# Loading and transposing an expert's rows as three tiles of 96 in a mixture-of-experts kernel

### What does this kernel compute?

```python
def _L0_ffn_ref(x, gate_w, w1, w2, w3):
    xt = x.reshape(-1, D)                     # 1024 x 256
    scores = xt @ gate_w.T
    top_w, top_idx = jax.lax.top_k(scores, 2)
    top_w = jax.nn.softmax(top_w, axis=-1)
    combine = jnp.zeros((T, E)).at[jnp.arange(T)[:, None], top_idx].add(top_w)
    y = jnp.zeros_like(xt)
    for e in range(E):                        # E = 8, hidden width 704
        h = jax.nn.silu(xt @ w1[e].T) * (xt @ w3[e].T)
        y = y + combine[:, e:e + 1] * (h @ w2[e].T)
    return y.reshape(orig_shape)
...
x = x + jnp.tanh(g_xattn[0]) * attention(layernorm(x), ctx)
x = x + jnp.tanh(g_ffn[0]) * _L0_ffn_ref(layernorm(x), ...)
```

### What does the change do?

The 288 rows come in by one transfer instead of two, and they lie on 96 partitions in three tiles (row 96m + p on partition p of tile m). TensorE transposes three tiles of 96 rows for each half in place of 128, 128 and 32. The layout of `xT` is the same as before, so nothing behind it changes; the count of transposes (six) and of transposed rows (288 in each half) stays too. TensorE waits for one transfer's 16 counts in place of 32.

```diff
+THIRD = CAP // 3
...
             def load_rows(n, at):
 
                 arrive(sp, "xT_done", 1, n)
-                sp.dma_start(xg[:, 0:2, :], xs_dram[at(0, 2 * P)].rearrange("(m p) d -> p m d", p=P)).then_inc(S["xg_in"], 16)
-                sp.dma_start(xg[0:CAP - 2 * P, 2, :], xs_dram[at(2 * P, CAP - 2 * P)]).then_inc(S["xg_in"], 16)
+                sp.dma_start(xg[0:THIRD], xs_dram[at(0, CAP)].rearrange("(m p) d -> p m d", p=THIRD)).then_inc(S["xg_in"], 16)
...
             def turn_rows(n):
 
-                arrive(pe, "xg_in", 32, n, 32)
+                arrive(pe, "xg_in", 16, n, 16)
                 arrive(pe, "xTs_done", 1, n)
                 for k in range(2):
-                    for m, (at, many) in enumerate(SLOTS):
-                        ins = nc.tensor.transpose(ps_xk[k][:, at:at + many], xg[0:many, m, k * P:(k + 1) * P],
-                                                  ident[0:many, 0:many])
+                    for m in range(3):
+                        ins = nc.tensor.transpose(ps_xk[k][:, m * THIRD:(m + 1) * THIRD], xg[0:THIRD, m, k * P:(k + 1) * P],
+                                                  ident[0:THIRD, 0:THIRD])
                 ins.then_inc(S["xT_done"], 1)
```

### Where does the old version spend its time?

The page is one execution under the profiler, slowest core; times in us unless marked ns, Lnnn a source line. Parts: engine busy times, 40 slices in busy tenths (PEclk is TensorE's granted clock), DMA queues, the critical chain, the costliest instruction groups (busy, mean ns, idle before and its releaser), DMA issues. The chain is left out here.

```text
span 369.0 us, 6801 instructions
## 1 busy us (share of the span) xinstructions
PE 318.7 (86%) x2428; PEld 252.1 (68%) x2428; DVE 202.8 (55%) x572; ACT 144.8 (39%) x272; POOL 106.5 (29%) x177
## 2 busy tenths in 40 slices
PE   3568999999999999999743199999999999999980
PEld 2257787887777887876522167878788887878760
DVE  3858888888888888988435014232324232323220
ACT  2417777767677676765623001111111101010200
POOL 6010000404043150736664710404131313223130
PEclk9769999999999999999975569999999999999996
DMA  6457757645455454411271211213131313120215
GB/s 217 159 169 214 219 165 239 177 109 156 144 159 178 111 178 141 122 32 30 34 299 54 61 33 34 32 34 32 34 32 35 32 36 31 37 30 5 30 21 134
DMA packets 26137, 36.79 MB, mean 100 GB/s; under 512 B 7008, under 2 KB 21344, under 8 KB 26080
## 3 DMA queue, kind: packets, MB, share of 16 engines
q1 hardware_dynamic: 22128, 31.80, 29.3%
q0 software_dynamic: 3968, 4.48, 7.6%
HBM read 24.18 MB, written 9.00 MB: 90 GB/s over the span
## 5 line engine op out<-in xcount | busy, mean ns | idle before, releaser
L720 DVE TENSOR_REDUCE mraw<-bank 128x2 f32<-128x512 f32 x128 | 84.0, 674 | 7.7 <-PE bank L957 7.2
L957 PE MATMUL bank<-kz,qs 128*128 128x256 f32 x256 | 60.0, 329 | 9.5 <-DMA kz<-ks 6.1
L515 POOL DMA_INDIRECT acc_dram<-work_a,cg x24 | 35.7, 1489 | 110.7 <-DVE work_a L924 72.9
L583 ACT ACTIVATE work_a<-ps_st 128x1024 f32<-128x1024 f32 x64 | 63.0, 1024 | 4.3 <-PE ps_st L966 4.3
L957 PEld LDWEIGHTS bank<-kz,qs 128*128 128x128 f32 x256 | 40.9, 195 | 18.8 <-issue 4.0
L1138 PE MATMUL ps_st<-work_a,w_sb 128*128 128x288 f32 x192 | 52.4, 418 | 0.0
L1138 PEld LDWEIGHTS ps_st<-work_a,w_sb 128*128 128x128 f32 x192 | 37.8, 197 | 10.7
L1138 PE MATMUL bank<-work_a,w_sb 128*128 128x288 f32 x160 | 43.9, 415 | 0.9 <-DVE work_a L901 0.9
L966 PE MATMUL ps_st<-q,kz 128*128 128x256 f32 x256 | 37.8, 290 | 0.0
L973 PE MATMUL ps_x<-work_a,work_b 128*32 128x256 f32 x512 | 37.0, 388 | 0.6 <-issue 0.6
L1138 PEld LDWEIGHTS bank<-work_a,w_sb 128*128 128x128 f32 x160 | 31.1, 195 | 9.2 <-DVE work_a L901 1.0
(11 more groups left out here) (146 smaller groups left out, 454.6 us busy)
## 6 DMA issues: line engine op xcount, KB each, us to landing
w_sb<-in_wts SPq DMA_DIRECT2D x28, 544.0 KB, 4.2
kz<-ks SPq DMA_DIRECT2D x128, 32.0 KB, 2.3
xs_dram<-zero SPq DMA_DIRECT2D x8, 288.0 KB, 3.4
w_sb<-in_wts SPq DMA_DIRECT2D x1, 2176.0 KB, 11.9
work_a<-xs_dram SPq DMA_DIRECT2D x8, 256.0 KB, 2.7
acc_dram<-x_sb SPq DMA_DIRECT2D x8, 128.0 KB, 3.5
x_sb<-in_xin SPq DMA_DIRECT2D x1, 896.0 KB, 6.9
cx_sb<-in_ctx SPq DMA_DIRECT2D x1, 896.0 KB, 5.9
```

The lines of the kernel that those rows point to most:

```text
L515: nc.gpsimd.indirect_dma_start(out=acc_dram, out_offset=bass.IndirectOffsetOnAxis(ap=cg[0:many, m, 0:1], axis=0), in_=ys[0:many, m, :], in ...
L583: nc.scalar.activation(es[:, c % 2, 2 * pair:2 * pair + 2, :, :].rearrange("p h k q -> p (h k q)"), ps_st[:, 2 * pair:2 * pair + 2, :].rea ...
L720: V.tensor_reduce(mraw[:, v % 2, h, :], turn_bank(v, h)[:].rearrange("p (k f) -> p k f", k=2), AX, ALU.max).then_inc(S["max_done"], 1)
L957: ins = mm(turn_bank(v, h)[:, qc * L:(qc + 1) * L], lhsT=qs[:, v % 4, qc * P:(qc + 1) * P], rhs=kz[:, v % 4, h, :], start=True, stop=True)
```

### How long did it take before?

| | |
|---|---|
| time, median of 3 runs (lowest, highest) | 370.23 us (368.8, 370.44) |
| profiled execution: its time, its span | 370.83 us, 369.0 us |
| PE busy over the span | 86% |
| granted TensorE clock, mean | 0.936 |
| six transposes of expert 0 in the chain that ended last | 1.77 us |
| six transposes of expert 1 in the same chain, and of each later one | 0.94 us |
| one expert in the middle (from its first transpose load to the next expert's) | 17.8 us |

### Did it help?

New time over old: 0.9902, so faster.

With the change the kernel takes 366.35 us (median of six runs, 365.36 to 367.33) against 370.34 us before (median of six, 368.8 to 370.81). The ratio is 0.9902, with a 95% interval of 0.9882 to 0.9921: about 1% faster. The profiled execution took 365.36 us, with a span of 363.6 us.

What follows compares the result with a forecast made beforehand. TensorE was taken to bound the kernel once the experts run. Seven experts' gaps (1.2 to 2.4 us), expert 0's transposes and its single transfer made 1.5 to 3.4 us; 1.8 us was taken, giving 368.4 us, range 366.6 to 370.5 us.

Steps and rivals of the forecast that it cites:

- TensorE bounds the kernel there: Once the experts run, transposes, `up` and `down` follow each other on TensorE's chain; only there can six transposes cost or give time.
- the gaps are changes of tile size, not a tax on small tiles: Mid-stream transposes: two 0.17 us gaps ahead of 32-row loads, read as the price of going from 128-row tiles to 32.
- The strongest way to the other side: Every load under 128 rows has a gap: four more of 0.17 us per expert, about 375 us; chance of slower 0.11.
- the weight loads and not the columns pace the six: An expert's six transposes: loads take 141 ns for 128 rows, 134 ns for 32; 96 rows should cost about as much.
- The size for each of seven experts, 0.17 to 0.34 us: Transposes of seven experts: up to two 0.17 us gaps go from each group, together 1.2 to 2.4 us.
- a new gap came ahead of the first load of `down`: From transposes into `down`, with tiles 32 columns wide: a gap may come back, leaving half of the 0.34 us saving.
- Expert 0's transposes, 0.3 to 0.6 us: Expert 0's transposes run at about half speed, 1.77 us against 0.94 us, and may give 0.3 to 0.6 us.
- The single transfer, up to 0.43 us: Expert 0's load: the second transfer was issued 0.43 us after the first; one saves up to that, less if rows land no sooner.
- The upper end of its own sum, 3.4 us: Whole kernel: top of the 1.5 to 3.4 us summed for seven experts, expert 0's transposes and the single transfer.
- What was set aside for gaps hidden behind the matmul before them: Transpose groups: part of the gaps may hide behind the preceding matmul, so 1.8 us was taken from 1.5 to 3.4 us.

### Why was the prediction right, and where it was too small?

**The main cause.** The kernel became faster since TensorE no longer changes the row size of its tiles inside each group of six transposes. Such a group took 1.03 us up to the first matmul behind it (of `down`, the multiplication back, whose tiles are 32 columns wide) with tiles of 128, 128 and 32 rows, and 0.59 us with three of 96. Seven such groups stand on the chain that ended last, and together with all that lies between them they took 3.06 us less. Leaving the tiles as they were and only putting both small ones last, which halves the changes (four to two, the one into `down` counted), took the group to 0.76 us and the time from 370.82 to 368.38 us. Transposing the small tile with all 128 rows, which leaves only the change into `down` and adds a third more columns, also gave 0.76 us, and 367.44 us. So neither fewer rows nor fewer columns is the cause, but the changes of size.

**That TensorE bounds the kernel there: right.** The saving even arrived in full: 0.44 us less for the group gave 0.43 us less for the period of an expert (17.79 to 17.36 us).

**That the gaps are changes of tile size, not a tax on small tiles: right.** With both tiles of 32 rows side by side only the first had a gap of 0.17 us ahead of its load, and three tiles of 96 rows had none. The Trainium skill, page "TensorEngine Tiling (Array Packing)", section "Key Properties", says that a change of the tiling mode drains TensorE; the trace agrees with a loss at such a change, with the idle 0.17 us ahead of a load that goes from 128 rows to 32. The strongest way to the other side, six gaps for tiles of fewer than 128 rows and some 375 us, did not come about.

**That the weight loads and not the columns pace the six: wrong, but nothing in the sum hung on it.** The prediction took the 141 ns of a load as the step of the group. With equal tiles the loads overlap and the columns set the pace: six tiles of 96 took 0.59 us and six of 128 took 0.76 us, and the 0.17 us between them is what 192 more columns make (0.16 us at 0.84 ns a column; eight `up` passes of 288 columns took 1.94 us). The change leaves the count of columns as it was.

**The size for each of seven experts, 0.17 to 0.34 us: too small, it measured 0.44 us.** This is the term that was mis-sized, for two reasons. First, the prediction counted only the two gaps that the weight loads show. Going back from 32 rows to 128 costs about as much and shows no gap there: the matmul behind the small tile started 0.17 us after it. A count of changes fits all four forms of the group. Taking the columns out at 0.84 ns each leaves 0.54 us for four changes before, 0.28 us for two with the small tiles last, and 0.11 us for the one into `down` in the padded kernel and in the changed one: an estimate of 0.11 to 0.14 us for each. A part of this belongs to the small tiles themselves. With both of them last the second started 0.08 us after the first, not 0.03 us as its columns would have it; with 0.08 us for each small tile 0.09 to 0.11 us are left for a change, and three changes fewer and two small tiles fewer make the 0.44 us. This split is an estimate from the starts in one group of each trace. Second, the forecast took away half in case a new gap came ahead of the first load of `down`. The step from transposes to `down` had its price already: there were 0.17 us between the last small tile's matmul (245.60 us in the trace before) and the first of `down` (245.77 us). After the change it was 0.18 us, for a tile of 96 columns. Nothing was to be paid anew.

**Expert 0's transposes, 0.3 to 0.6 us: right.** They took 1.21 us in place of 1.77 us, 0.56 us less at half the clock.

**The single transfer, up to 0.43 us: no gain was shown.** The first transpose followed the first issue by 4.96 us after the change and by 4.99 us before it. Over all six traces it was 4.78 to 4.99 us with two transfers and 4.62 and 4.96 us with one. The changed tiles loaded by two transfers ran at 367.33 us beside 367.56 us for the change itself. That leaving out the second issue brings the first rows in up to 0.43 us earlier was not borne out; a smaller saving can be neither shown nor excluded.

**The sum.** 3.06 us and 0.56 us make 3.6 us; the medians differ by 4.0 us in the first set of runs and by 3.3 us in a second one, taken beside the experiments. What lies between these two and 3.6 us was not traced to a cause. The forecast was 368.4 us, 1.8 us below the time before, with 366.6 to 370.5 us as its range; in the first set the kernel took 366.35 us, just below it, and the ratio's interval, 0.9882 to 0.9921, lies wholly under the forecast's 0.995. The direction and the mechanism held, the size was half of what came. The upper end of its own sum, 3.4 us, came closer, but partly by luck: it held 0.43 us for the single transfer, which was not seen, and lacked the changes back to 128 rows, which were there. What was set aside for gaps hidden behind the matmul before them was not there to be set aside.

### What carries over to other kernels?

On an engine that is full, look at the sequence of tile shapes, not at the sizes alone. In this kernel each change of TensorE's tile shape between 128 and 32 rows, or into tiles of 32 columns, cost an estimated 0.09 to 0.14 us, about as much as passing a tile of 128 columns (0.11 us), so equal tiles, or at least equal ones side by side, pay, and even padding a small tile did. Count the changes in both directions and compare the starts of the matmuls, since the idle time of the weight loads shows only a part of them.

### What was not expected of the hardware?

- A tile of 96 rows ran as one of 128 did: its load took 141 ns on average, like that of 128 rows, and none of the changes between them and the `up` blocks of 128 rows showed a gap.
- Going from 32 rows to 128 cost about as much as the way there, 0.17 us between the starts of two matmuls of which the first passes 32 columns, with no gap marked in the weight loads to show for it.
- The granted clock came back to 2.4 GHz at about 215.9 us in one trace of the changed kernel and at about 218.8 us in the other, in the midst of the same work. Expert 0's `up` blocks took 12.70 and 13.55 us. Of the 5.5 us between the first two traces 1.2 us lay there, which is why two single traces overstate this change.
